# Earlier normalising, another output tick and a shorter lead in two attentions, six banks and kept sums in layer 1's collection

## What was changed

In stage f1c there are six PSUM banks for the sums; the first 12 batches are copied out by ScalarE and added to X by GpSimd, the last four are added by VectorE at the end, and the statistics of a block's rows are taken at chunks 8 to 11 of the next. In layer 2's attention LEAD goes from 18 to 14 ticks and LAG from W + 6 to W + 8, and the output (OUT) stays at the same tick; the normalising of the next pair is two ticks earlier, the bias is added to X at tick 8 of the pair, the slots of queries and keys are issued in three ticks instead of six, and ScalarE waits for the memset of the values in front of its first copy into them. In layer 0's attention the output is one tick later, and GpSimd's division stands ahead of the sums of the preparation. Tick DONE + 14 becomes OUT everywhere, and DONE + 16 becomes OUT + 2.

```diff
         self.scale = scale
-        self.LEAD, self.LAG = lead, self.W + 6
+        self.LEAD, self.LAG = lead, self.W + lag
         self.SB, self.NV = stacks, values
         self.G = heads * n // 1024
         self.BANK_QUADS = 1 if n == P else 2
         self.DONE = lead + self.LAG + 2 * self.W + 3
+        self.OUT = self.DONE + out
         N, C, G = self.N, self.C, self.G
...
     def ticks(self):
-        return range(self.W * (B - 2) + self.DONE + 17)
+        return range(self.W * (B - 2) + self.OUT + 3)
 
...
         a = Attention(nc, st, rows, "a0", heads=16, width=8, n=256, halves=2, scale=1.0 / float(np.sqrt(8.0)), lead=32,
-                      stacks=3, values=4)
-        W, LEAD, DONE = a.W, a.LEAD, a.DONE
+                      stacks=3, values=4, out=15)
+        W, LEAD, DONE, OUT = a.W, a.LEAD, a.DONE, a.OUT
         xn = st.sb("xn", [P, 2, D])
...
                             a.pool_normalise(pool, 2 * q + u, xn[:, u, :])
+                    if (q := a.pair_at(g, DONE + 13)) is not None:
+                        a.pool_divide(pool, q)
                     if (q := a.pair_at(g, 14)) is not None:
...
                                                 ALU.subtract).then_inc(a.low_ready, 1)
-                    if (q := a.pair_at(g, DONE + 13)) is not None:
-                        a.pool_divide(pool, q)
                     a.pool_deviation(pool, g)
...
                         used["v"] += 1
-                    if (q := a.pair_at(g, DONE + 14)) is not None:
+                    if (q := a.pair_at(g, OUT)) is not None:
                         m_free()
...
     with Stage(nc, "a2") as st:
-        a = Attention(nc, st, rows, "a2", heads=32, width=8, n=128, halves=2, scale=1.0 / float(np.sqrt(8.0)), lead=18,
-                      stacks=4, values=5)
-        W, LEAD, DONE = a.W, a.LEAD, a.DONE
+        a = Attention(nc, st, rows, "a2", heads=32, width=8, n=128, halves=2, scale=1.0 / float(np.sqrt(8.0)), lead=14,
+                      stacks=4, values=5, out=16, lag=8)
+        W, LEAD, DONE, OUT = a.W, a.LEAD, a.DONE, a.OUT
         xn = st.sb("xn", [P, 2, D])
...
                     for i in range(6):
-                        if (q := a.pair_at(g, 8 + i)) is not None:
+                        if (q := a.pair_at(g, 8 + i // 2)) is not None:
                             slot(q, i)
...
                         a.pool_split(pool, b)
-                    if (q := a.pair_at(g, 0)) is not None:
+                    if (q := 0 if g == 0 else a.pair_at(g, 6 - 2 * W)) is not None:
                         wait(pool, x_done, q)
                         for u in range(2):
                             a.pool_normalise(pool, 2 * q + u, xn[:, u, :])
+                    if (q := a.pair_at(g, 8)) is not None:
                         pool.wait_ge(a.xn_ready, 2 * q + 2)
...
                                                 ALU.subtract).then_inc(a.low_ready, 1)
-                    if (q := a.pair_at(g, DONE + 13)) is not None:
+                    if (q := a.pair_at(g, OUT - 1)) is not None:
                         a.pool_divide(pool, q)
...
             def _(act):
-                act.wait_ge(a.preset, a.presets())
                 for g in a.ticks():
...
                         nc.scalar.copy(r[0:64, 2, :], a.m_ps[0:64, 0:D]).then_inc(k_taken, 1)
+                        if q == 0:
+                            act.wait_ge(a.preset, a.presets())
                         wait(act, a.av_done, 2 * a.QUADS * (q - a.NV + 1))
...
                 pos_ps = ct.ps("pos_ps", [P, 2, 512])
-                out_ps = ct.ps("out_ps", [P, 4, 512])
+                BANKS, HELD = 6, B - 4
+                out_ps = ct.ps("out_ps", [P, BANKS, 512])
+                kept = ct.sb("kept", [P, HELD, 2 * D])
                 const_in = ct.sem("const_in")
                 spread_done = ct.sem("spread_done")
                 back_ready = ct.sem("back_ready")
                 summed = ct.sem("summed")
+                kept_out = ct.sem("kept_out")
+                high_added = ct.sem("high_added")
                 added = ct.sem("added")
...
                                 if q == 0:
-                                    wait(pe, added, 4 * (tb - 1) + t + 1)
-                                mm = nc.tensor.matmul(out_ps[:, t, :], back[:, q % 2, t * P:t * P + P],
+                                    wait(pe, kept_out, 4 * tb + t - BANKS + 1)
+                                mm = nc.tensor.matmul(out_ps[:, (4 * tb + t) % BANKS, :], back[:, q % 2, t * P:t * P + P],
                                                       results[:, q, :, :].rearrange("p k n -> p (k n)"),
...
                                                     ALU.is_equal).then_inc(back_ready, 1)
-                            if tb > 0 and q < 4:
-                                rows.dve_stats(4 * (tb - 1) + q)
-                            if q == Q - 1 and tb == 3:
-                                rows.dve_variance(dve, 0, 12)
-                            if q == Q - 1:
-                                dve.wait_ge(summed, n + 1)
-                                for t in range(4):
-                                    x = X[:, tb * 4 + t, :]
-                                    nc.vector.tensor_tensor(x, x, out_ps[:, t, 0:D], ALU.add)
-                                    nc.vector.drain()
-                                    nc.vector.tensor_tensor(x, x, out_ps[:, t, D:2 * D], ALU.add).then_inc(added, 1)
-                                dve.wait_ge(added, 4 * tb + 4)
-                        for b in range(12, B):
+                            if tb > 0 and 8 <= q < 12:
+                                dve.wait_ge(added, tb)
+                                rows.dve_stats(4 * (tb - 1) + q - 8)
+                            if n == 4 * Q - 1:
+                                rows.dve_variance(dve, 0, HELD)
+                        dve.wait_ge(summed, 4 * Q)
+                        for b in range(HELD, B):
+                            x, k = X[:, b, :], b % BANKS
+                            nc.vector.tensor_tensor(x, x, out_ps[:, k, 0:D], ALU.add)
+                            nc.vector.drain()
+                            nc.vector.tensor_tensor(x, x, out_ps[:, k, D:2 * D], ALU.add)
+                        nc.vector.drain()
+                        for b in range(HELD, B):
                             rows.dve_stats(b)
-                        rows.dve_variance(dve, 12, B)
+                        rows.dve_variance(dve, HELD, B)
+
+                    @block.scalar
+                    def _(act):
+                        for b in range(HELD):
+                            act.wait_ge(summed, Q * (b // 4) + Q)
+                            nc.scalar.copy(kept[:, b, :], out_ps[:, b % BANKS, :]).then_inc(kept_out, 1)
 
                     @block.gpsimd
                     def _(pool):
-                        rows.pool_deviation(pool, 1, 0, 12)
-                        rows.pool_deviation(pool, 2, 12, B)
+                        for tb in range(HELD // 4):
+                            k = slice(4 * tb, 4 * tb + 4)
+                            pool.wait_ge(kept_out, 4 * tb + 4)
+                            nc.gpsimd.tensor_tensor(X[:, k, :], X[:, k, :], kept[:, k, 0:D], ALU.add).then_inc(high_added, 1)
+                            pool.wait_ge(high_added, tb + 1)
+                            nc.gpsimd.tensor_tensor(X[:, k, :], X[:, k, :], kept[:, k, D:2 * D], ALU.add).then_inc(added, 1)
+                        rows.pool_deviation(pool, 1, 0, HELD)
+                        rows.pool_deviation(pool, 2, HELD, B)
 
 
 

```

More of the change, by code:

```diff
@@ L186, with __init__ @@
     RING = 3
-    def __init__(self, nc, st, rows, name, heads, width, n, halves, scale, lead, stacks, values):
+    def __init__(self, nc, st, rows, name, heads, width, n, halves, scale, lead, stacks, values, out=14, lag=6):
         self.nc, self.st, self.rows, self.X, self.name = nc, st, rows, rows.X, name
@@ L491, in pool_deviation @@
     def pool_deviation(self, pool, g):
-        if (q := self.pair_at(g, self.DONE + 16)) is not None and q >= B // 2 - 2:
+        if (q := self.pair_at(g, self.OUT + 2)) is not None and q >= B // 2 - 2:
             if q == B // 2 - 2:
@@ L501, in dve_rows @@
     def dve_rows(self, dve, g):
-        if (q := self.pair_at(g, self.DONE + 16)) is not None:
+        if (q := self.pair_at(g, self.OUT + 2)) is not None:
             dve.wait_ge(self.added, q + 1)
```

## What the kernel has to compute

```python
x = x + _L0_xattn_ref(_layernorm(x), ctx, ctx, ...)   # 16 heads, rotary, softmax
x = x + _L0_ffn_ref(_layernorm(x), ...)
x = x + _L1_xattn_ref(_layernorm(x), ctx, ctx)
x = x + _L1_ffn_ref(_layernorm(x), ...)               # 32 experts, 6 of them per token, and a shared one
x = x + _L2_xattn_ref(_layernorm(x), ctx, ctx, ...)   # 32 query heads on 8 key heads, softmax
x = x + _L2_ffn_ref(_layernorm(x), ...)
x = x + _L3_xattn_ref(_layernorm(x), ctx, ...)
x = x + _L3_ffn_ref(_layernorm(x), ...)
```

## The kernel as it stood

| what | before |
|---|---|
| time, median of 3 runs | 2837.04 us (2834.32 to 2837.44) |
| the profiled execution's own time | 2834.09 us |
| its span | 2832.3 us |
| granted TensorE clock, mean | 0.904 of full speed |
| TensorE matmul busy | 2294.6 us (81%) |
| VectorE busy | 1838.1 us (65%) |
| ScalarE busy | 1516.0 us (54%) |
| GpSimd busy | 1499.8 us (53%) |
| collection of layer 1, 829 to 926 us: TensorE / VectorE / GpSimd busy | 79.98 / 64.81 / 2.27 us of 97 |
| layer 2's attention, 1000 to 1130 us: TensorE / VectorE / ScalarE / GpSimd busy | 102.09 / 74.77 / 79.20 / 47.47 us of 130 |
| layer 0's attention, 130 to 290 us: the same | 139.55 / 114.98 / 115.56 / 57.86 us of 160 |

### One profiled run, no edit

The page is one execution under the profiler, slowest core; times in us unless marked ns, Lnnn a source line. Parts: engine busy times, 40 slices in busy tenths (PEclk is TensorE's granted clock), DMA queues, the critical chain, the costliest instruction groups (busy, mean ns, idle before and its releaser), DMA issues. The chain is left out here.

```text
span 2832.3 us, 45749 instructions
## 1 busy us (share of the span) xinstructions
PE 2294.6 (81%) x14565; PEld 1665.8 (59%) x14574; DVE 1838.1 (65%) x3821; ACT 1516.0 (54%) x3393; POOL 1499.8 (53%) x1491
## 2 busy tenths in 40 slices
PE   4898244978988487599279999976999997999998
PEld 2333022547545243487257777755888886788886
DVE  4777585755546255355478888866788885666565
ACT  0767383752120156344368888865878874344443
POOL 5542105510000443286078888836888884788883
PEclk9999665989999589799689999988999998999999
DMA  5242103532040433242300000011000000344443
GB/s 137 65 97 65 50 0 91 159 104 111 1 184 1 92 70 88 66 120 77 110 1 1 0 0 0 1 45 42 6 4 6 4 1 18 104 110 116 115 111 87
DMA packets 119445, 174.20 MB, mean 62 GB/s; under 512 B 25597, under 2 KB 79005, under 8 KB 116207
## 3 DMA queue, kind: packets, MB, share of 16 engines
q1 hardware_dynamic: 118703, 171.58, 21.4%
q10 hardware_dynamic: 576, 0.52, 0.1%
HBM read 122.06 MB, written 11.48 MB: 47 GB/s over the span
## 5 line engine op out<-in xcount | busy, mean ns | idle before, releaser
L526 DVE TENSOR_REDUCE a_mraw<-a_wave_ps 128x4 f32<-128x1024 f32 (+1 forms) x256 | 308.1, 1218 | 125.2 <-PE a_wave_ps L358 122.4
L414 ACT ACTIVATE a_et<-a_wave_ps 128x1024 f32<-128x1024 f32 x256 | 262.5, 1027 | 137.8 <-PE a_wave_ps L375 134.5
L2937 POOL TENSOR_SCALAR a3o_raw<-a3o_raw,a3o_mu,a3o_dev 128x128 f32<-128x128 f32 x320 | 305.2, 966 | 5.6 <-issue 5.6
L2937 POOL TENSOR_SCALAR a3x_raw<-a3x_raw,a3x_mu,a3x_dev 128x128 f32<-128x128 f32 x320 | 280.2, 888 | 4.8 <-issue 4.8
L146 POOL TENSOR_TENSOR row_rstd<-row_var,row_half 128x14 f32<-128x14 f32 (+6 forms) x15 | 26.1, 1740 | 378.4 <-DVE row_var L141 378.4
L1752 DVE TENSOR_TENSOR f3e_hidden_low<-f3e_hidden,f3e_hidden_high 128x512 fp32r<-128x512 f32 x96 | 115.9, 1207 | 126.4 <-ACT f3e_hidden_high L1705 125.9
L392 PE MATMUL a_o_ps<-a_et,a_vt 128*32 128x256 f32 x2048 | 169.8, 404 | 18.8 <-ACT a_osb L444 17.2
L1613 POOL TENSOR_TENSOR f3e_product<-f3e_silu,f3e_up 128x512 f32<-128x512 f32 x96 | 143.4, 1497 | 73.0 <-PE f3e_u_ps L1632 46.0
L358 PE MATMUL a_wave_ps<-a_ks,a_qs 64*128 64x256 bf16 (+2 forms) x1280 | 121.1, 266 | 25.3 <-DMA a_ks<-a_parts 11.5
L1698 ACT ACTIVATE f3e_silu<-f3e_g_ps 128x512 f32<-128x512 f32 x96 | 57.4, 598 | 144.1 <-PE f3e_g_ps L1632 137.1
L2928 POOL TENSOR_TENSOR a3o_dev<-a3o_var,a3o_minus_half 128x24 f32<-128x24 f32 x16 | 68.8, 4303 | 118.0 <-DVE a3o_var L3228 118.0
(11 more groups left out here) (483 smaller groups left out, 6847.8 us busy)
## 6 DMA issues: line engine op xcount, KB each, us to landing
f_w<-in_f_w SPq DMA_DIRECT2D x16, 1216.0 KB, 8.7
a_qs<-a_parts SPq DMA_DIRECT2D x144, 128.0 KB, 2.4
f_raw<-in_f_w SPq DMA_DIRECT2D x60, 256.0 KB, 2.7
a_ks<-a_parts SPq DMA_DIRECT2D x96, 128.0 KB, 2.4
f3e_spread<-f3e_shares SPq DMA_DIRECT2D x64, 192.0 KB, 3.0
f2e_spread<-f2e_shares SPq DMA_DIRECT2D x36, 256.0 KB, 3.3
f3e_spread<-f3e_shares SPq DMA_DIRECT2D x64, 128.0 KB, 3.1
f_raw<-in_f_w SPq DMA_DIRECT2D x60, 128.0 KB, 2.7
```

The costliest lines, as they stand in the source:

```text
L414: self.nc.scalar.activation(self.et[:, g % self.WAVES_HELD, :, :], self.wave_ps[:, self.second_place[g][0], :, :], ACT.Exp, scale=self.sca ...
L526: v.tensor_reduce(out, wave.rearrange("p u (c n) -> p u c n", n=N), AX.X, ALU.max).then_inc(self.max_taken, 1)
L2937: mm = nc.gpsimd.tensor_scalar(head, head, mu[:, h:h + 1], dev[:, h:h + 1], ALU.subtract, ALU.mult)
```

## On the chip

Run time went down by 1.6%.

The changed kernel took 2794.30 us, the median of four runs (2789.37 to 2799.41), against 2837.24 us before: a ratio of 0.984, 95% interval 0.9805 to 0.9875, so 1.6% faster. Run once more later, it took 2790.61 us (ratio 0.9816, 0.979 to 0.9841).

What follows compares the result with a forecast made beforehand. The prediction took three places to be held by waits, not busy work: layer 1's collection, layer 2's and layer 0's attention. Savings of 17 + 16 + 5 = 38 us gave 2799 us from 2837, range 2782 to 2817.

Steps and rivals of the forecast that it cites:

- The collection: Layer 1: six banks, ScalarE's copies and GpSimd's adds cut 5.9 us at each of three boundaries to about 0.3; about -17 us.
- Layer 2's attention: An earlier first wave and earlier normalising, less what preparation and ticks with one pass take back: net about -16 us.
- TensorE's waits on the normalised rows: Layer 2's attention: normalising two ticks ahead removes most of TensorE's 9.6 us of waiting on xn.
- an earlier first wave: Layer 2's attention: less lead, slots issued sooner and the memset's wait moved start the first wave some 12 us earlier.
- preparation between waves: Layer 2's attention: preparing the third pair now falls among the waves and takes some gain back; no separate size.
- ticks with one pass alone: Layer 2's attention: two more ticks run with only one pass, counted against the gain; no separate size.
- Layer 0's attention: Later output and earlier division end TensorE's 9.4 us on `on`; division waits for its DMA before ScalarE's sum; 5 us kept.
- The way to the other side: Both attentions: waiting GpSimd delays ScalarE's casts and wave buffers, 16 pairs at 2.5 us; about 2860 us; slower given 0.03.

## Afterwards

### Why the prediction held in its sum, and where its steps missed

The change cut the time from 2837.2 to 2794.3 us, 42.9 us, where 38 were forecast. The main cause is layer 2's attention, which went from 242.0 to 211.8 us, and in it the normalising of a pair two ticks earlier, which alone took 20.8 us off; after it come layer 1's collection, from 99.6 to 83.6 us, and layer 0's attention, which ended 6.7 us earlier. That is 53 us. The sum stood closer to the time than its steps did, because untouched stages of the profiled execution ran some 8 us longer, which nobody had forecast; their time differed by up to 10 us between executions of the same code, so part of the closeness is luck.

**The collection (forecast 17 us, measured 16.1): right.** It was said that TensorE loses 5.9 us at each of three block boundaries while VectorE empties four banks and only then makes the next selection matrix, and that six banks with ScalarE's copies leave about 0.3 us of it. They left 0.5 us at the boundary that was read. With the old collection put back alone, TensorE again waited 4.05 us at the boundary, the collection took 99.7 us, and the whole took 2807.65 us, 13.4 more.

**Layer 2's attention (forecast 16 us, measured 30.2): the mechanism was there, the term for TensorE's waits on the normalised rows was mis-sized, and the larger share was put down to the wrong edits.** The forecast gave some 12 us to an earlier first wave, from a shorter lead, quicker slots and a moved memset wait; up to 9.6 us to TensorE's waits for the normalised rows; and, by its net, took some 5 off for preparation between waves and for ticks with one pass alone. Three things failed:

- The early normalising is the main cause, at 20.8 us and not 9.6. Put alone into the kernel before, together with the bias that moves with it, it took this stage from 242.0 to 221.2 us, 20.8 of the 30.2, and the whole down by 23.5 us. With the normalising alone put back in the changed kernel, the stage took 232.8 us, 17.0 to 20.9 more over three traces of the changed stage. The 9.6 us were read from a window that left out the start; over the whole stage TensorE waited 26.0 us for these rows. Such a wait also seems to cost more than itself: with the early normalising put into the kernel before, the waits fell by 13.2 us and the busy time of the stage's 1424 matmuls by 8.5, from 159.6 us at a granted clock of 0.79 to 151.1 at 0.85, and the two make up the 20.8 within a microsecond. The Trainium skill, TensorE: Matmul & The Clock Gate, Part 1, says that "the default state is throttled, and activity releases the throttle"; these two clocks agree with it. The size of the second part is less sure: the two traces with these waits had 158.2 and 159.6 us of busy time, but three traces of the changed stage differ among themselves, from 147.0 to 154.0.
- The earlier first wave came as forecast, 13.4 us sooner, but the end did not follow by as much. With the normalising late and all else changed, the first wave was as early as in the changed kernel (32.9 us into the stage), and the stage took 232.8 us, 9.2 less than before. With the early normalising, the old lead and the old distance between the passes the first wave came after 36.6 us, later than that, and the stage took 221.2. With that lead, the quicker slots and the moved memset wait together moved the end by 0.2 us (221.2 to 221.05), which is nothing that one trace each can show.
- That two more ticks with one pass alone take time back is not what was seen. LEAD 14 without the longer distance between the passes took 225.8 us, with TensorE waiting 10.2 us for the DMA of the maxima, and with the distance 211.8 to 215.8. LEAD 18 with the old distance took 221.05. So the shorter lead did not pay without the longer distance, and the pair of them is worth 5 to 9 us in the traces; in the whole time that is within the noise. The longer distance with the old lead was not run, so it may be that the distance alone does it.

**Layer 0's attention (forecast 5 us, measured 6.7 by the start of the next stage).** Over the traces with and without the change the next stage starts 5.6 to 8.2 us earlier. TensorE's waits for the divided outputs fell from 23.1 to 12.5 us; one at the stage's end is left. The forecast feared that the division, ahead of the sums, would hold up ScalarE, and it did: ScalarE's waits for these sums rose from 5.0 to 11.4 us, and TensorE's for ScalarE's copies of the outputs from 7.0 to 13.5. The two edits of this stage were not run apart, so how they share the gain is open.

**The way to the other side** was that GpSimd, held by the reciprocals' DMA or the early normalising, would stall both attentions at every pair, 40 us in all. In layer 0 it came in small, as the waits above show: TensorE's longer waits for ScalarE are 6.5 us. In layer 2 it did not come: ScalarE waited 5.2 us for GpSimd's sums before and after, and with the early normalising the stage got shorter.

Not settled: the 3 to 4 us by which layer 3's attention, whose code is the same everywhere, was longer in both traces of the changed kernel and in one other.

### What to carry to other kernels

An engine that works in order and feeds two others passes its waits on to both, so a small operation of another engine in front of it (2.43 us of GpSimd) belongs a tick or two earlier; count such waits over the whole stage, its start included, and look at what the matmuls lose at a lower clock after them. An earlier start counts only as far as the end follows: here, with the normalising late, the start moved by 13 us and the end by 9, and a shorter lead without a longer distance between the passes did not pay. Accumulators that an idle engine can copy out, with two spare banks to go on in, took nearly the whole boundary (5.4 of 5.9 us) off the engine that feeds the matmuls.

### What the runs showed of the hardware

The same code of layer 2's attention, in three executions, had granted clocks of 0.89, 0.87 and 0.84 over the stage, 147.0, 148.4 and 154.0 us of TensorE's busy time, and lengths of 211.8, 213.2 and 215.8 us, so a single trace settles no difference of 4 us in a stage.
